# Edge stage of a GNN: six of twelve chunks gathered by matmul, T's last columns with swapped operands, small work moved between stages

**Profile.** The page is one execution under the profiler, slowest core; times in us unless marked ns, Lnnn a source line. Parts: engine busy times, 40 slices in busy tenths (PEclk is TensorE's granted clock), DMA queues, the critical chain, the costliest instruction groups (busy, mean ns, idle before and its releaser), DMA issues. The chain is left out here.

```text
span 531.5 us, 8439 instructions
## 1 busy us (share of the span) xinstructions
PE 378.4 (71%) x2412; PEld 284.1 (53%) x2412; DVE 327.7 (62%) x559; ACT 79.7 (15%) x140; POOL 261.6 (49%) x294
## 2 busy tenths in 40 slices
PE   0408369588989982455959494949762799999985
PEld 0206256266767971345948494848631455555545
DVE  3747324343434401543959585958748999999971
ACT  1202013022211100100101000101002122222220
POOL 1147767676666102005456555554620866666610
PEclk9956669556999996596979797987965799999995
DMA  5437834123312301226445453554420000000001
GB/s 152 108 101 223 197 117 140 24 80 102 94 46 84 66 0 54 65 87 174 123 122 172 123 171 115 176 153 130 140 48 8 3 16 15 15 14 14 15 12 40
DMA packets 30484, 46.98 MB, mean 88 GB/s; under 512 B 12160, under 2 KB 18466, under 8 KB 30335
## 3 DMA queue, kind: packets, MB, share of 16 engines
q1 hardware_dynamic: 21605, 31.36, 19.6%
q0 software_dynamic: 7040, 14.43, 10.7%
q10 hardware_dynamic: 1818, 0.94, 0.7%
HBM read 43.78 MB, written 2.93 MB: 88 GB/s over the span
## 5 line engine op out<-in xcount | busy, mean ns | idle before, releaser
L1012 POOL DMA_INDIRECT qg<-qtab,idx x88 | 85.3, 970 | 93.4 <-DVE pr L1101 40.6
L564 POOL DMA_INDIRECT mg<-mtab,src_i x88 | 94.7, 1076 | 41.2 <-issue 25.7
L1352 DVE TENSOR_SCALAR oh<-iota_n,src_f 128x500 fp32r<-128x500 f32 x135 | 87.2, 699 | 0.0
L1211 POOL TENSOR_TENSOR Z<-aparts,maskv 128x256 fp32r x88 | 67.9, 792 | 34.7 <-PE psum L1298 25.5
L1048 PE MATMUL psum<-QT,ohT 125*128 125x256 f32 x352 | 53.3, 301 | 39.7 <-issue 39.7
L1298 PE MATMUL psum<-oh,Z 128*128 128x500 f32 x264 | 72.8, 413 | 11.6 <-DVE Z L1211 11.6
L743 DVE TENSOR_TENSOR X<-hid,maskw 128x792 f32<-128x792 f32 x33 | 32.1, 982 | 69.6 <-ACT hid L695 29.3
L1060 PE MATMUL psum<-kwe,st 128*128 128x256 f32 x264 | 71.0, 426 | 3.7 <-issue 3.2
L1298 PEld LDWEIGHTS psum<-oh,Z 128*128 128x128 f32 x264 | 47.8, 194 | 44.3 <-DVE oh L1352 32.5
L1048 PEld LDWEIGHTS psum<-QT,ohT 125*128 125x128 f32 x352 | 48.3, 200 | 43.1 <-issue 42.5
L1101 DVE TENSOR_TENSOR pr<-psum,qg 128x1024 f32<-128x1024 f32 x33 | 40.2, 1218 | 43.2 <-remote 21.6
(11 more groups left out here) (176 smaller groups left out, 339.8 us busy)
## 6 DMA issues: line engine op xcount, KB each, us to landing
ea<-in_ea SPq DMA_DIRECT2D x13, 768.0 KB, 14.8
rows<-dst_d SPq DMA_DIRECT2D x33, 128.0 KB
st<-in_ea SPq DMA_DIRECT2D x33, 128.0 KB
Tbd<-in_Tbd SPq DMA_DIRECT2D x1, 2176.0 KB
srows<-src_d SPq DMA_DIRECT2D x1, 1750.0 KB
mg<-mtab,src_i POOLq DMA_INDIRECT x88
qg<-qtab,idx POOLq DMA_INDIRECT x88
vwin<-vtab SPq DMA_DIRECT2D x44, 32.0 KB
```

The source lines that it names most:

```text
L564: pl.indirect_dma_start(mg[k % 2][:, q * 4 + c, :], None, mtab, bass.IndirectOffsetOnAxis(s.src_i[:, at:at + 1], 0))\
L1012: pl.indirect_dma_start(qg[v][:, c, :], None, qtab, bass.IndirectOffsetOnAxis(idx[p][:, at:at + 1], 0))\
L1211: return eng.tensor_tensor(Z[u][:, c, :, :].rearrange("p k (f w h) -> p (k f) w h", f=PAIRS, h=2), weights.unsqueeze(2).to_broadcast([P, H ...
L1352: nc.vector.tensor_scalar(oh[u][:, c, :], s.iota_n[:, :], s.src_f[:, ds(g * AV + c, 1)], None, ALU.is_equal).then_inc(oh_ready, 1)
```

**Timings so far.**

- median of 3 runs: 535.56 us (533.57 to 551.5)
- the profiled execution: 533.34 us, its span 531.5 us
- TensorE matmul busy: 378.4 us (71%)
- VectorE busy: 327.7 us (62%)
- GpSimd busy: 261.6 us (49%)
- ScalarE busy: 79.7 us (15%)
- indirect gathers of edges 0 (L564): 88, 94.7 us busy
- granted TensorE clock, mean: 0.827

**Task.**

```python
h = jnp.maximum(_layernorm(x, axis=-1), 0.0)
x = x + _L0_gnn_ref(h, edge_attr_128, edge_index_t, edge_weight, ...)
h = jnp.maximum(_layernorm(x, axis=-1), 0.0)
x = x + _L1_gnn_ref(h, edge_attr_64, ..., edge_index)

# _L0_gnn_ref: 500 nodes, 16500 edges sorted by their target, H = 64, KH = 32
msg = jax.nn.relu(_bn(layer_input[node_in] @ w1 + b1, ...))
kern = (jax.nn.relu(edge_input @ kw1 + kb1) @ kw2 + kb2).reshape(-1, H + 1, H)
msg = jnp.einsum('ejk,ek->ej', kern[:, 1:, :], msg) + kern[:, 0, :]
update = jax.ops.segment_sum(msg * edge_weight[:, None], node_out, num_segments=N)
update = jax.nn.relu(_bn(update, ...))
out = _bn(update @ w2 + b2, ...)
```

**Change tried.** PE gathers chunks 0 to 5 of each unit 0 to 6 (WIDE = 7); the last two go to a second bank, by `srows2` and a wider one-hot. ScalarE copies the high part into mg and VectorE adds the low one in place. T is applied to the columns of the first eight units (HEAD = 8) behind units 8 and 9, their turning and targets go behind unit 10, and the columns of the last three units are multiplied with BT as the stationary operand, so that the result needs no turning. The zero rows and the node tables are loaded in the edge stage, the counting of rounds 1 and 2 is done in nodes 1, and layer statistics of nodes 1 are taken by halves.

```diff
-SEG_END = (6, 9, 11)
-SEGS = len(SEG_END)
+HEAD = 8
+WIDE = 7
+LOOPS = WIDE // 2
...
+HC = HEAD * UC
+TC = HS - HC
 ROUNDS = -(-N // WIN)
-PC = 99
-NPC = HS // PC
+NPC = 3
+PC = HC // NPC
...
             sp.wait_ge(nodes_ready, 1)
             for par in range(2):
-                sp.dma_start(node_d[par].rearrange("(g k w) -> g k w", k=2, w=WIN), nodes[:, par:C4:2, :]).then_inc(node_out, 16)
-            sp.wait_ge(pool, 7)
-            sp.dma_start(ktab[N:, :], zero[:, :]).then_inc(rows_out, 16)
-            for f in range(PAIRS):
-                sp.dma_start(vtab[f, N:, :], zero[0:WINV, 0:VROW]).then_inc(rows_out, 16)
-            sp.wait_ge(node_out, 32)
-            sp.dma_start(s.node[:, :, :], node_d.rearrange("f (q j) -> q f j", j=NPC)).then_inc(s.node_in, 16)
-            sp.wait_ge(rows_out, 32 + 16 * PAIRS)
+                sp.dma_start(node_d[par].rearrange("(g k w) -> g k w", k=2, w=WIN), s.nodes[:, par:C4:2, :]).then_inc(s.node_out, 16)
...
+            act.wait_ge(sqrt_in, 1)
+            act.activation(vr[:, :], vv[:, :], ACT.Sqrt).then_inc(vv_ready, 1)
             act.wait_ge(cols_ready, 1)
             for k in range(2):
                 act.wait_ge(hT_done, k + 1)
                 act.activation(hT[:, k, :], s.ps[k][:, 0:N], ACT.Relu, bias=s.shift[:, k:k + 1], scale=s.scale[:, k:k + 1]).then_inc(hT_ready, 1)
-            act.wait_ge(sqrt_in, 1)
-            act.activation(vr[:, :], vv[:, :], ACT.Sqrt).then_inc(vv_ready, 1)
             act.wait_ge(mm_done, 1)
...
-            ve.wait_ge(vv_ready, 1)
-            nc.vector.reciprocal(vr[:, :], vr[:, :]).then_inc(vr_ready, 1)
-            ch(nc.vector.tensor_reduce(top3[:, :], hi3[:, :].rearrange("p (g a) -> p g a", a=AV), AX, ALU.max))
-            ch.link(nc.vector.tensor_reduce(top12[:, :], hi3[:, :].rearrange("p (g a) -> p g a", a=AB), AX, ALU.max))
-            ch(nc.vector.tensor_scalar(s.wn[:, :], lob12[:, :], slot[:, :], None, ALU.add))
-            ch(nc.vector.tensor_copy(s.start[:, :], lob12[0:1, :]))
-            ch(nc.vector.tensor_copy(s.lo3_i[:, :], lob3[0:1, :]))
-            ch(nc.vector.tensor_tensor(top3[:, :], top3[:, :], lob3[0:1, :], ALU.subtract))
-            ch.link(nc.vector.tensor_tensor(top12[:, :], top12[:, :], lob12[0:1, :], ALU.subtract))
-            ch(nc.vector.tensor_reduce(span3[:, :], top3[:, :], AX, ALU.max))
-            ch.link(nc.vector.tensor_reduce(span12[:, :], top12[:, :], AX, ALU.max))
-            count_rounds(WIN1, span12, s.rounds1)
-            count_rounds(WINV, span3, s.rounds2)
...
         @block.sync
         def _(sp):
+            sp.wait_ge(s.m_out, 16)
             for k in range(2, 4):
                 load_edges(sp, a, s, k, k)
...
+            k2 = slice(ks.start, WIDE)
...
+            sp.wait_ge(s.node_out, 32)
+            sp.dma_start(s.node[0:PC, :, 0:NPC], node_d[:, 0:HC].rearrange("f (q j) -> q f j", j=NPC)).then_inc(s.node_in, 16)
+            for f in range(2):
+                sp.dma_start(s.node[:, f, NPC:], node_d[f, HC:].rearrange("(q o) -> q o", o=1)).then_inc(s.node_in, 16)
             sp.dma_start(s.Tbd[:, :, :].rearrange("p i j -> p (i j)"), a["Tbd"]).then_inc(s.t_in, 16)
+            sp.dma_start(ktab[N:, :], s.updT[:, 0:D]).then_inc(s.rows_out, 16)
+            for f in range(PAIRS):
+                sp.dma_start(vtab[f, N:, :], s.updT[0:WINV, 0:VROW]).then_inc(s.rows_out, 16)
             with sp.Fori(0, rounds(sp)) as r:
...
-                for c in range(4):
+                for c in range(6 if wide else 4):
                     for b in range(NB):
-                        last = nc.tensor.matmul(s.ps[2][:, c * P:(c + 1) * P], ohT[p][:, b, c * P:(c + 1) * P], s.Mt[:, b, :],
+                        last = nc.tensor.matmul(s.ps[(2, 7)[c // 4]][:, c % 4 * P:(c % 4 + 1) * P], ohT[p][:, b, c * P:(c + 1) * P], s.Mt[:, b, :],
                                                 start=(b == 0), stop=(b == NB - 1))
...
-                with pe.Fori(0, SEG_END[0] // 2) as t:
+                with pe.Fori(0, LOOPS) as t:
                     for p in range(2):
...
-                    unit(k, k // 2, k % 2, table, UNITS - 1 - k)
+                        unit(t * 2 + p, t, p, True)
...
+                def head_T(k, q):
+                    slot = (k - HEAD) * QUADS + q
...
+                    last = apply_T(KJ * slot // slots, KJ * (slot + 1) // slots)
+                    if slot == slots - 1:
+                        last.then_inc(ut_done, 1)
+
+                def head_U(q):
+                    if q == 0:
+                        pe.wait_ge(ut_kept, r + 2)
+                        for j in range(NPC):
+                            last = nc.tensor.transpose(s.ps[7][0:PC, j * P:(j + 1) * P], UT[:, j:HC:NPC], s.ident[:, :])
+                        last.then_inc(u_done, 1)
+                    if q == 1:
+                        pe.wait_ge(sel_ready, r + 1)
+                        for part in range(2):
+                            pe.wait_ge(u_kept, r * 4 + (part + 1))
+                            for j in range(NPC):
+                                targets(part, j, part == 0 and j == 0, False)
+
+                for k in range(2 * LOOPS, UNITS):
+                    behind = None
+                    if k >= HEAD:
+                        behind = head_U if k == UNITS - 1 else (lambda q, k=k: head_T(k, q))
+                    unit(k, k // 2, k % 2, False, behind, UNITS - 1 - k)
...
-                apply_T(SEGS - 1, 0, KJ).then_inc(ut_done, 1)
...
-                for j in range(NPC):
-                    last = nc.tensor.transpose(s.ps[7][0:PC, j * P:(j + 1) * P], UT[:, j:HS:NPC], s.ident[:, :])
+                for i in range(KJ):
+                    last = nc.tensor.matmul(s.ps[6][0:TC, 0:P], BT[:, i, HC:], s.Tbd[:, i, :], start=(i == 0), stop=(i == KJ - 1))
...
                 for part in range(2):
-                    pe.wait_ge(u_kept, r * 2 + (part + 1))
-                    for f in range(2):
-                        for j in range(NPC):
-                            last = nc.tensor.matmul(s.ps[0][0:H0, 0:N], U[:, part, j, f * H0:(f + 1) * H0], sel[:, f, j, :],
-                                                    start=(part == 0 and f == 0 and j == 0), stop=(part == 1 and f == 1 and j == NPC - 1))
+                    pe.wait_ge(u_kept, r * 4 + (part + 3))
+                    last = targets(part, NPC, False, part == 1)
...
+            def keep_high(r, k):
+                act.wait_ge(g_done, r * UNITS + k + 1)
+                act.wait_ge(bt_done, (r * UNITS + k) * QUADS + 2)
+                for h, part in enumerate(parts(k, 0)):
+                    last = nc.scalar.activation(mg[k % 2][:, 4 * h:6 - 2 * (1 - h), :], part, ACT.Copy)
+                last.then_inc(hi_kept, 1)
...
+                    if k == UNITS - 1:
+                        act.wait_ge(ut_done, r + 1)
+                        nc.scalar.activation(UT[:, :], s.ps[6][:, 0:HC], ACT.Copy).then_inc(ut_kept, 1)
                     for q in range(QUADS):
+                        if k == UNITS - 1 and q == 1:
+                            act.wait_ge(u_done, r * 2 + 1)
+                            nc.scalar.activation(U[0:PC, 0, 0:NPC, :].rearrange("p a j -> p (a j)"), s.ps[7][0:PC, 0:NPC * P], ACT.Copy).then_inc(u_kept, 1)
...
                     for b in range(NB):
-                        last = nc.vector.tensor_scalar(ohT[k % 2][:, b, :], s.srows[:, k, :], s.nodeid[:, b:b + 1], None, ALU.is_equal)
+                        last = nc.vector.tensor_scalar(ohT[k % 2][:, b, 0:SE], s.srows[:, k, :], s.nodeid[:, b:b + 1], None, ALU.is_equal)
+                        if k < WIDE:
+                            last = nc.vector.tensor_scalar(ohT[k % 2][:, b, SE:], s.srows2[:, k, :], s.nodeid[:, b:b + 1], None, ALU.is_equal)
                     last.then_inc(oh_ready, 1)
...
-                    ve.wait_ge(g_done, n + 1)
-                    ve.wait_ge(bt_done, n * QUADS + 1)
-                    parts = s.ps[2][:, :].rearrange("p (c a j) -> p c a j", a=2, j=H0)
-                    nc.vector.tensor_copy(mglo[:, :, :], parts[:, :, 1, :]).then_inc(lo_kept, 1)
-                    ve.wait_ge(lo_kept, n + 1)
-                    nc.vector.tensor_tensor(mg[k % 2][:, 0:4, :], parts[:, :, 0, :], mglo[:, :, :], ALU.add).then_inc(g_kept, 1)
+                    ve.wait_ge(hi_kept, n + 1)
+                    for h, part in enumerate(parts(k, 1)):
+                        to = mg[k % 2][:, 4 * h:6 - 2 * (1 - h), :]
+                        last = nc.vector.tensor_tensor(to, part, to, ALU.add)
+                    last.then_inc(g_kept, 1)
...
-            ve.wait_ge(out0_done, 1)
             for b in range(2):
-                ch(nc.vector.tensor_tensor(s.xres[:, 2 * b:2 * b + 2, :], s.ps[b][0:NP, :].rearrange("p (b d) -> p b d", b=2),
-                                           s.xres[:, 2 * b:2 * b + 2, :], ALU.add))
-            ch.wait()
+                ve.wait_ge(out0_done, b + 1)
```

(174 more changed lines are left out.)

41 lines of the change are left out of this document (19 added, 22 removed).

**Effect.** Faster: a run takes 4.1% less time than it did.

The changed kernel took 514.38 us (median of 10 runs) against 535.99 us for the kernel before (10 runs): a ratio of 0.9587 with an interval of 0.954 to 0.9634, which is 22 us less (20 to 25). Beside the experiments, on another chip, the ratio was 0.9578 (0.9508 to 0.9647). The profiled execution took 516.45 us, its span 514.6 us; that span is among the longer ones of the changed kernel, so the two traces differ by 16.9 us and not by 22.

A forecast was written before the change was run, and what follows sets the result against it. It took GpSimd to be no longer the only pace, with TensorE pacing the units at a clock of 0.50. Start 6, tail 4, inside 3 and statistics 1 sum to 14 us, from 535.6 to about 521 us, range 508 to 532.

The forecast's parts named there:

- Fewer gathers: Inside the first edge stage's units: 14 gathers fewer take 19 us off GpSimd, TensorE gets 7 to 13 more; 3 us net gain.
- The strongest rival, TensorE at the low clock: Units 0 to 6: TensorE already paces, added matmuls cost 13 us, time near 533 us; chance 0.34 for within 2%.
- The start: Opening of the first edge stage: loads and small VectorE work move away, so the first gather comes about 6 us earlier.
- The tail: End of the first edge stage, T's last columns with operands swapped: 6.2 us should become about 2.2, 4 us gained.
- The layer statistics: Statistics taken between the two halves: 1 us gained.

**Why the prediction was right in sum, and where its steps failed.**

**Fewer gathers: the direction was right, the size too small.** The prediction took GpSimd to be no longer the only pace and counted 3 us net inside the units. With TensorE gathering four chunks again, and all else as in the change, the kernel had a ratio of 0.9744 (0.9617 to 0.987) to the one before, against 0.9578 (0.9508 to 0.9647) on another chip: the 14 gathers are worth about 9 us (0.0166 x 539), net of the 56 added matmuls. These intervals overlap a little. On one and the same chip it took 526.43 us, and the changed kernel with only one load moved 514.37: 12 us. From the first gather to updT, the sum that ends the stage, the four traces with 88 gathers took 159.5 to 162.0 us and the five with 74 took 144.3 to 150.2, again some 12 us. So the gathers are worth 9 to 12 of the 22 us, the largest part that an experiment shows. The evidence that gathers pace this stage is the run with 44 instead of 88 of them and the same instructions on TensorE, VectorE and ScalarE: its ratio was 0.8967 against 0.9744, 42 us less, about 0.95 us for each gather. The prediction read GpSimd's 15 us of waiting, in all, as TensorE being the pace; but TensorE is itself held up while gathers run. In the variant with 88 gathers a run of eight matmuls, which takes 0.85 to 1.7 us elsewhere in that trace, took 10.0 us from 57.3 us on, with gathers back to back. That the gathers do this through the feed of TensorE's instructions is argued from this, not shown.

**The strongest rival, TensorE at the low clock, did not come true.** The added matmuls were to cost 13 us at a clock of 0.50; the busy time of the gathering matmuls rose by 6.5 us (29.4 to 35.9). From unit 1 to unit 8 the changed kernel took 76.8 us at a mean granted clock of 0.87 in one trace and 74.0 us at 0.71 in another: the stretch does not follow the clock. With half the gathers the granted clock of that stretch was 0.94, near the upper level (2.4 GHz), and not 0.69, with the same matmuls on TensorE, so the low clock there goes with the hold-ups. One thing that run leaves open: the messages left out are zeros, and no run changes the data alone, so a part of the higher clock may come from them. The clock alone would not give the 22 us by which that stretch was shorter, since the changed kernel took about the same at 0.87 and at 0.71.

**The drain was missed.** The prediction counted the edges of the stage and left out the 7.8 us between updT and VectorE's next instruction. In the kernel before it is a drain of GpSimd's queue, 7264 ns, that begins only after GpSimd's wait for the end of the round. The diff takes that wait out, a line that does no work. With the wait put back the traces show a drain of 6.1 us and a gap of 7.3 us again, in both of two runs. In the time it counts for a less certain amount: 0.9662 against 0.9578 for the changed kernel (4.5 us), and 0.9892 and 0.9986 for the kernel before with only this wait moved (5.8 and 0.8 us of its time). The intervals are 0.006 to 0.007 to either side, so the full 7 us of the traces are not shown to reach the end.

**The start: 6 us forecast, 1.2 found.** The block did open 6.4 us earlier, at 31.9 us. But the first gather went from 40.28 to 39.13 only, since it waits for the store of mtab, the table that the gathers read, issued at 25.2 and 25.4 us and done near 37 in the changed kernel, where SyncE waits for it too and goes on at 37.00. The step that failed was to look at who opens the block and not at what the first gather waits for. Moving a load of 768 KB from ahead of it left the first gather at 39.1 us, so what makes the store take 11 us stays open.

**The tail: 4 us forecast, 4.6 found, but paid for.** From the end of T (the table's matmuls) to updT it takes 1.8 instead of 6.4 us, and T's 68 last matmuls cost 7.6 us, as forecast. Yet from the last gather to updT the stretch grew from 26.2 to 28.5 us: T's other columns, which the kernel before takes behind units 6 to 10, are now taken behind units 8 and 9 alone, where the gathers end. From unit 8 to unit 10 it took 28.6 us instead of 21.2. The prediction saw the crowding and put it into the net figure of the units; it belongs to the tail. The whole tells the same: with T's new order and the short tail but 88 gathers, the stretch from the first gather to updT took 159.5 us, against 159.5 in the kernel before and 161.6 and 162.0 in it with only GpSimd's wait moved. So the tail's 4.6 us left 0 to 2.5 us there.

**The layer statistics: 1 us forecast, 0.8 found** (from the next stage's first work to the first gather of the score stage, 29.1 instead of 29.9 us).

So 521 us lay near 514 partly by luck: about 5 us too much for the start stood against the drain, which was not counted, and the gathers, which brought more. The main cause of the gain is that 14 indirect gathers left a stage that gathers pace (9 us by the ratios, 12 on one chip), with the hidden drain next (7 us in the traces, about 4.5 in the time). By the ratios some 8 us are left for the rest; by the traces 12 for the gathers, 7 for the drain, 1.2 for the start, 0.8 for the statistics and 0 to 2.5 for T's order and the tail make up the 22. The small ones rest on one or two traces and were not measured one by one. The score stage took 7.2 us more in this trace, in unchanged code; in nine other traces it took from 165 to 179 us, so this says nothing on the change.

The gather's own row is no measure of its cost. The Trainium skill, "Perfetto Trace Analysis", section "DMA Instruction — SWDGE (GPSIMD)", says that the profiler's end of such an instruction is when the descriptors are written, not when the data has moved. The trace agrees: the two gathers of unit 0's group 1 end at 42.11 us, and TensorE, waiting for them, starts at 47.07 us.

**What to carry to other kernels.**

When an engine that issues indirect gathers looks idle now and then, it may still pace the stage: take half of the gathers out and look at the whole stage, before deciding that TensorE sets the time. At the end of every block, look at the queues' drains and at the wait in front of them; a wait that only holds an engine to the end puts its drain on the path. And when the start of a stage moves, follow the first real instruction's own wait, not the barrier.

**What the runs showed of the hardware.**

GpSimd's drain at the end of the edge stage takes 6.1 to 7.3 us even when its last gather was issued 27 to 31 us before (173.5 and 200.7 us in the kernel before). Where it follows the gathers at once its record is 8.1 to 13.1 us long, but begins while the last gathers still run; it ends 6.2 to 8.4 us after the last gather's row in the seven traces that have it so. At the end of the first node stage, where GpSimd had issued no gathers, its drain took 0.8 to 1.0 us, and the other engines' drains at the end of the edge stage took 0.01 to 0.04 us. TensorE's granted clock was 0.69 over the units 1 to 7 with 88 gathers and 0.94 over the same matmuls with 44 of them left out. The stretch from the first to the last gather took 1.5 us per gather with 88 of them, 1.6 to 1.7 with 74 and 2.0 with 44, though one row lasts about 1 us.
